# Whole projections in place of halves, and an uneven spread of the maxima, in a fused cross-attention and mixture-of-experts kernel

## The diff under test

Projections are placed whole in place of in halves, at about every second of the places they had: q and k are six products of 512 columns, and v and `oP` are two tiles of six products of 256 columns each, in one turn of the ring. VectorE adds both tiles of an `oP` in one operation, and ScalarE empties a q, k or v bank in one of 512 columns. The maxima of a quad are no longer spread evenly: a group that holds a projection gets a share of 3, any other a share of 7, so one maximum in the former and up to three in the latter. Where a group has only one maximum it goes between the third and the fourth score; a third one goes behind the fourth score. Projections come directly after the maxima, ahead of the other jobs.

```diff
--- before.py
+++ after.py
@@ -35,10 +35,10 @@
 
 AHEAD = 4
 LEAD = 3
-PLAN = [(18, (26, 27, 28, 30), (), (3, 12), (9, 10, 11, 14, 16, 17, 18, 19), ()),
-        (None, (), (4, 5, 6, 7, 9, 10, 11, 12), (7, 16), (18, 19, 20, 22, 23, 24, 25, 27), (13, 14, 15, 16)),
-        (-6, (3, 4, 6, 7), (13, 14, 15, 16, 17, 18, 19, 20), (), (), (8, 10, 11, 12)),
-        (None, (), (), (), (), (8, 10, 11, 12))]
+PLAN = [(18, (26, 28), (), (3, 12), (9, 11, 16, 18), ()),
+        (None, (), (4, 6, 9, 11), (7, 16), (18, 20, 23, 25), (13, 15)),
+        (-6, (3, 6), (13, 15, 17, 19), (), (), (8, 11)),
+        (None, (), (), (), (), (8, 11))]
 
 
 def final(order, *begin):
@@ -67,24 +67,27 @@
         g, t = 32 * b, b + 1
         x, q, v, c, k, o = PLAN[b]
         if b == 0:
-            timed += [(n + 2.2, ("q", 1, n // 2, n % 2)) for n in range(4)] + [(5.5, ("rope", 1, 2))]
+            timed += [(2 * n + 2.2, ("q", 1, n)) for n in range(2)] + [(5.5, ("rope", 1, 2))]
         if x is not None:
             r = 2 if b == 0 else t
             timed += [(g + x + n, ("xn", r, n)) for n in range(QT)] + [(g + x + 6.2, ("xT", r))]
-            timed += [(g + at + 0.2, ("q", r, n // 2, n % 2)) for n, at in enumerate(q)] + [(g + q[-1] + 0.5, ("rope", r, 2))]
-        timed += [(g + at + 0.2, ("v", t, n // 4, n // 2 % 2, n % 2)) for n, at in enumerate(v)]
+            timed += [(g + at + 0.2, ("q", r, n)) for n, at in enumerate(q)] + [(g + q[-1] + 0.5, ("rope", r, 2))]
+        timed += [(g + at + 0.2, ("v", t, n // 2, n % 2)) for n, at in enumerate(v)]
         if k:
             timed += [(g + at + 0.5, ("c", t + 1, n)) for n, at in enumerate(c)]
-            timed += [(g + at + 0.2, ("k", t + 1, n // 4, n // 2 % 2, n % 2)) for n, at in enumerate(k)] + [(g + k[4 * n + 3] + 0.5, ("rope", t + 1, n)) for n in range(2)]
+            timed += [(g + at + 0.2, ("k", t + 1, n // 2, n % 2)) for n, at in enumerate(k)] + [(g + k[2 * n + 1] + 0.5, ("rope", t + 1, n)) for n in range(2)]
         if b > 0:
-            timed += [(g + 2.2, ("oT", b - 1))] + [(g + at + 0.2, ("oP", b - 1, n // 2, n % 2)) for n, at in enumerate(o)]
+            timed += [(g + 2.2, ("oT", b - 1))] + [(g + at + 0.2, ("oP", b - 1, n)) for n, at in enumerate(o)]
     for quad in range(QUADS - 1):
         timed.append((8 * quad + 9.1, ("out", quad)))
     timed += [(GROUPS - 12.8, ("oT0", B - 1)), (GROUPS - 9.5, ("oP0", B - 1))]
+    full = {int(t) for t, j in timed if j[0] in ("q", "k", "v", "oP")}
     for quad in range(1, QUADS):
         first, last = max(8 * (quad - 1) - LEAD, 0), 8 * quad - LEAD
         todo = maxes(quad)[AHEAD if quad == 1 else 0:]
-        timed += [(first + (last - first) * n / (len(todo) - 2), j) for n, j in enumerate(todo[:-2])] + [(last - 0.01, todo[-2]), (last + 0.1, todo[-1])]
+        shares = [3 if g in full else 7 for g in range(first, last)]
+        upto = [sum(shares[:n + 1]) * (len(todo) - 2) / sum(shares) for n in range(len(shares))]
+        timed += [(first + next(i for i, c in enumerate(upto) if c > n + 0.45) + n / 100, j) for n, j in enumerate(todo[:-2])] + [(last - 0.01, todo[-2]), (last + 0.1, todo[-1])]
     timed.sort(key=lambda x: x[0])
     late = 1 + max(int(t) for t, j in timed if j[0] in ("max", "nm", "mxt"))
 
@@ -92,11 +95,13 @@
 
         here = [j for t, j in timed if int(t) == g]
         tops, rest = [[j for j in here if (j[0] == "max") == is_max] for is_max in (True, False)]
+        whole = [j for j in rest if j[0] in ("q", "k", "v", "oP")]
         if g >= late:
             return [("job", ("pair", g)), ("score", 4 * g + 2), ("score", 4 * g + 3), ("weigh", g - 1)] + [("job", j) for j in rest]
-        steps = [("score", 4 * g)] + [("job", j) for j in tops[:1]] + [("score", 4 * g + 1)] + [("weigh", g - 1)] * (g > 0)
-        steps += [("score", 4 * g + 2)] + [("job", j) for j in tops[1:2]] + [("score", 4 * g + 3)]
-        return steps + [("job", j) for j in tops[2:] + rest]
+        fore, tops = (tops[:1], tops[1:]) if len(tops) > 1 else ([], tops)
+        steps = [("score", 4 * g)] + [("job", j) for j in fore] + [("score", 4 * g + 1)] + [("weigh", g - 1)] * (g > 0)
+        steps += [("score", 4 * g + 2)] + [("job", j) for j in tops[:1]] + [("score", 4 * g + 3)]
+        return steps + [("job", j) for j in tops[1:] + whole + [j for j in rest if j not in whole]]
 
     steps = [steps_of(g) for g in range(GROUPS)]
     after = [("moments", 0), ("warm", GROUPS), ("out", QUADS - 1), ("warm", GROUPS + 1), ("oT1", B - 1), ("warm", GROUPS + 2), ("oP1", B - 1, 0), ("tile0", 0), ("oP1", B - 1, 1), ("warm", GROUPS + 3)]
@@ -803,9 +808,9 @@
                                                rec[:, :].rearrange("p (q h e) -> p q h e", q=QT, e=1).to_broadcast([P, QT, 4, DK]),
                                                ALU.mult)
             elif kind == "oP":
-                b, n, i = j[1:]
-                xb = xt[:, QT * b + 2 * n + i, :]
-                last = nc.vector.tensor_tensor(xb, slot[:, columns((i,))], xb, ALU.add)
+                b, n = j[1:]
+                xb = xt[:, QT * b + 2 * n:QT * b + 2 * n + 2, :]
+                last = nc.vector.tensor_tensor(xb, slot.rearrange("p (t d) -> p t d", d=D), xb, ALU.add)
             elif kind == "oP1":
                 b, n = j[1:]
                 xb = xt[:, QT * b + 2 * n:QT * b + 2 * n + 2, :]
@@ -885,9 +890,11 @@
                 for i in j[4:] or range(2):
                     last = product(slot[:, columns((i,))], context(g, slice(P * (2 * n + i), P * (2 * n + i) + P)), weight("v"))
                 return last
-            b, n, i = j[1:]
-            t = 2 * n + i
-            return product(slot[:, columns((i,))], transposed("oT", slice(P * t, P * t + P)), weight("o"))
+            b, n = j[1:]
+            for i in range(2):
+                t = 2 * n + i
+                last = product(slot[:, columns((i,))], transposed("oT", slice(P * t, P * t + P)), weight("o"))
+            return last
 
         def part(slot, k, t, a, c):
 
```

## What the kernel has to compute

```python
B, S, D, H = (4, 512, 256, 16); DK = D // H        # contexts have 1024 tokens
query = split_heads(q @ w_q.T)                     # q = layernorm(x)
key_ = split_heads(k @ w_k.T)                      # k = v = ctx_1024
value = split_heads(v @ w_v.T)
query, key_ = _rope(query), _rope(key_)
scores = jnp.einsum('bhqd,bhkd->bhqk', query, key_) / np.sqrt(DK)
scores = jnp.where(mask[:, None, None, :] == 0, -10000.0, scores)
attn = jax.nn.softmax(scores, axis=-1)
x = jnp.einsum('bhqk,bhkd->bhqd', attn, value)
x = x.transpose(0, 2, 1, 3).reshape(q.shape[0], -1, H * DK) @ w_o.T
...
x = x + _L0_xattn_ref(_layernorm(x), ctx_1024, ctx_1024, mask, w_q, w_k, w_v, w_o)
x = x + _L0_ffn_ref(_layernorm(x), ...)            # self-attention, then 8 experts, 2 of them for each token
```

## The kernel as it stood

| | before |
|---|---|
| median of 3 runs | 771.73 us (770.2 to 773.01) |
| profiled execution | 770.57 us, span 768.8 us |
| TensorE (PE) busy | 694.8 us, 90% |
| VectorE (DVE) busy | 556.8 us, 72% |
| ScalarE (ACT) busy | 494.4 us, 64% |
| GpSimd (POOL) busy | 354.6 us, 46% |
| exponential, `probs<-narrow` 128x512, ScalarE | x492, mean 599 ns |

### One profiled run, no edit

How to read it: one execution, slowest core, us unless ns; L and a number is a source line. 1 busy time by engine, 2 the same in 40 slices (tenths; PEclk the granted TensorE clock), 3 DMA queues, 4 the chain that set the end, 5 groups by cost and what they waited for, 6 DMA issues and landing times. The chain is left out here.

```text
span 768.8 us, 13563 instructions
## 1 busy us (share of the span) xinstructions
PE 694.8 (90%) x4426; PEld 430.5 (56%) x4426; DVE 556.8 (72%) x919; ACT 494.4 (64%) x984; POOL 354.6 (46%) x262
## 2 busy tenths in 40 slices
PE   3288899999999999999999999889977789999996
PEld 2266444444444444444333433767766779889895
DVE  4998787888878788888889962478984336555553
ACT  2032587878777887777787679557653066776763
POOL 4957754954120392459398800000057503544444
PEclk9778899999999999999999999999997889999999
DMA  9675378488575653278877700399258446533321
GB/s 260 215 249 184 123 246 270 131 267 274 179 252 145 175 194 121 86 226 282 253 252 272 261 25 1 94 339 377 28 111 321 105 106 137 81 36 41 36 27 21
DMA packets 59719, 130.73 MB, mean 170 GB/s; under 512 B 8868, under 2 KB 26308, under 8 KB 58196
## 3 DMA queue, kind: packets, MB, share of 16 engines
q1 hardware_dynamic: 33364, 72.86, 28.5%
q0 software_dynamic: 16848, 35.95, 18.5%
q10 hardware_dynamic: 9440, 21.06, 9.2%
HBM read 80.80 MB, written 69.39 MB: 195 GB/s over the span
## 5 line engine op out<-in xcount | busy, mean ns | idle before, releaser
L781 DVE TENSOR_REDUCE mx<-wide 128x2 f32<-128x1024 f32 x256 | 307.1, 1223 | 56.0 <-PE wide L935 54.5
L643 ACT ACTIVATE probs<-narrow 128x512 f32<-128x512 f32 x492 | 265.6, 599 | 74.8 <-PE narrow L974 72.9
L974 PE MATMUL narrow<-qst,kst 51*128 51x512 f32 x492 | 184.9, 448 | 0.8 <-ACT probs L643 0.2
L935 PE MATMUL wide<-kst,qst 49*128 49x512 f32 x512 | 169.7, 455 | 8.8 <-DVE mx L781 6.1
L974 PEld LDWEIGHTS narrow<-qst,kst 51*128 51x128 f32 x492 | 79.1, 185 | 132.9 <-ACT probs L643 53.5
L989 PE MATMUL values<-probs,vaug 128*17 128x512 f32 x1024 | 135.6, 601 | 1.4 <-ACT probs L643 0.8
L1739 POOL DMA_INDIRECT out<-res,token x39 | 60.9, 1563 | 95.8 <-DMA out<-res,token 59.6
L935 PEld LDWEIGHTS wide<-kst,qst 49*128 49x128 f32 x512 | 69.9, 187 | 20.4 <-DVE mx L781 13.0
L1271 POOL DMA_DIRECT2D out<-xt x4 | 5.5, 1375 | 113.8 <-DVE xt L1466 113.8
L1764 ACT ACTIVATE h_hi<-narrow 128x512 fp32r<-128x512 f32 x39 | 23.4, 599 | 42.4 <-PE narrow L1844 42.4
L474 POOL TENSOR_TENSOR turn_b<-turn_a,tab 128x1024 f32<-128x1024 f32 x10 | 24.1, 2409 | 43.8 <-ACT turn_a L637 43.3
(11 more groups left out here) (291 smaller groups left out, 1367.2 us busy)
## 6 DMA issues: line engine op xcount, KB each, us to landing
list_rows<-in_w ACTq DMA_DIRECT2D x56, 342.0 KB, 5.5
kst<-k_pieces SPq DMA_DIRECT2D x14, 784.0 KB
k_pieces<-turn_a SPq DMA_DIRECT2D x16, 512.0 KB, 4.2
w_hi<-w_hi SPq DMA_DIRECT2D x16, 512.0 KB
w_lo<-w_lo SPq DMA_DIRECT2D x16, 512.0 KB
turn_a<-in_w POOLq DMA_DIRECT2D x11, 512.0 KB, 5.5
w_hi<-turn_b POOLq DMA_DIRECT2D x11, 512.0 KB, 2.9
w_lo<-turn_a POOLq DMA_DIRECT2D x11, 512.0 KB, 4.5
```

The source lines that it names most:

```text
L643: nc.scalar.activation(probs[:, n % NP, :], score_bank(n), ACT.Exp, scale=DK ** -0.5).then_inc(exp_done, 1)
L781: last = nc.vector.tensor_reduce(mx[quad % 2][:, qt, :, hp, kh], slot[:, :, :], axis=AX.X, op=ALU.max)
L935: last = nc.tensor.matmul(slot[:, i, :], qst[u % 3][r:r + R_MAX, h, P * qt:P * qt + P], kst[u % 3][r:r + R_MAX, h, 512 * kh:512 * kh + 512 ...
L974: nc.tensor.matmul(score_bank(n), kst[u % 3][r:r + R_ALL, h, P * kt:P * kt + P], qst[u % 3][r:r + R_ALL, h, :], start=True, stop=True).the ...
```

## On the chip

Change in run time: +3.5%.

The changed kernel took 802.72 us in the median (797.04 to 807.46), the kernel before, run beside it, 774.92 us. The ratio is 1.0352, with a 95% interval of 1.0303 to 1.0401: slower by 3.5%, where a gain of 0.4% was forecast. The profiled execution took 801.24 us, its span is 799.4 us.

What follows compares the result with a forecast made beforehand. TensorE was taken to set the pace; 28 pairs of groups at 6.30 or 6.36 us for 6.44 summed to 3.1 us less, reaching the end almost whole. Forecast 768.5 us, range 763.5 to 773.5.

Steps and rivals of the forecast that it cites:

- The cost of a whole projection: On TensorE, a whole q or k product takes 1.58 us, a whole v or output product 1.64 us.
- the 2.31 of the rest: On TensorE, the scores, two maxima and the weighing of a group with half a projection take 2.31 us.
- 3.65 and 3.71: Group time in us with a whole q or k, and with a whole v or output product, one maximum moved out.
- The group next to it: Neighbour group with three maxima needs 2.55 us of TensorE and was kept at 2.65 us.
- idle time of VectorE in the group with one maximum: Expected to carry the neighbour's three maxima, which need 3.67 us of VectorE, with two wide PSUM buffers.
- The rival: VectorE holds the three-maxima group to about 2.95 us; kernel 4 to 5 us slower, 776 us; slower by over 0.3%: 0.17.
- its own pairs of 6.60 and 6.66 us: Group with a whole projection plus three-maxima neighbour at about 2.95 us; the prediction put this pair at 6.6 us.
- A maximum less in the group with the projection: Moving a maximum out of the group with a whole projection takes about 0.24 us of TensorE with it.
- the sum of the prediction: Pairs of groups at 6.30 or 6.36 us for 6.44: 14 x 0.14 + 14 x 0.08 = 3.1 us less.

## Afterwards

### Why the prediction was wrong

The prediction said 768.5 us (763.5 to 773.5) and called a gain likeliest; the changed kernel took 802.7 us, 3.5% more than the kernel before (1.0352, 1.0303 to 1.0401).

**The main cause.** The uneven spread of the maxima is the largest cost, and an order on GpSimd that the change swapped unawares is the second. With the uneven spread three maxima can fall between two weighings, and TensorE then waits for VectorE to free a wide buffer: 3.70 us in place of 2.65. The changed kernel took 1.0352 times the kernel before; with the maxima spread evenly again it was 1.0165 (785.0 us), with the old GpSimd order again 1.0228 (792.0 us), with both 1.0049 (775.2 us, interval 0.9996 to 1.0101). So the spread is worth 1.8 to 1.9%, about 14 us, by either route, and the order 1.2%, 9 to 10 us. The middle two intervals reach 1% to either side and overlap, so the times alone do not say which of the two is larger. The traces do, one execution of each: from the third weighing to the 118th, the stretch behind the slow start of the groups, the changed kernel took 395.1 us, with the even spread 374.3, with the old GpSimd order 383.6, with both 366.1, and the kernel before 365.3. There the spread is worth 17.5 to 20.8 us and the order 8.2 to 11.6. What is left, the whole projections, is within what the runs can resolve.

**The cost of a whole projection: right.** It was put at 1.58 us for q and k and measured at 1.60 (159.86 - 158.26). For v and the output product it was put at 1.64; the intervals with one take 3.94 us, less the 2.31 of the rest 1.63 us. The groups that hold one still took 3.90 and 3.94 us where 3.65 and 3.71 were forecast, because of the maximum taken out of them, below.

**The group next to it: wrong, and this is the step that failed most.** It was kept at 2.65 us although it has three maxima. At full clock it takes 3.70 us wherever the group behind it begins with a maximum. Then three maxima fall between two weighings, three reductions of 1.22 us need 3.67 us, and TensorE can be only two buffers ahead. In the changed kernel PE waited 16 times, 10.3 us in all, for a wide buffer; with an even spread 3 times, 1.1 us. Where the group behind has its only maximum late, after the weighing, the interval stays at 2.65 us (weighings at 123.13 and 125.79).

The prediction reckoned that idle time of VectorE in the group with one maximum would carry the three. That time comes before them, and TensorE goes through the kernel's products in one order: the third maximum waits for a buffer, and the score and the weighing behind it, which need no buffer of that kind, wait as well. The rival was named and sized at 2.95 us for such a group, 776 us for the kernel, 4 to 5 us slower (its own pairs of 6.60 and 6.66 us add up to 5.3). At 3.70 us it is 1.05 us each, 11.5 us in the eleven such intervals from the third weighing on, in the trace with the old GpSimd order and the uneven spread against the one with both parts undone.

The other 6 us between those two traces lie in four intervals, and a backlog of VectorE is not what they show. In two of them TensorE waited 1.52 and 0.96 us for the step that turns a quad's maxima into rows of the queries, small VectorE operations on 128x16 that take about 0.18 us elsewhere. In the changed kernel, VectorE and then POOL:

```profile
165.97 1.23 DVE L786 TENSOR_REDUCE mx<-wide 128x2 f32<-128x1024 f32 x1 [0.21 <-PE wide L942]
167.23 0.19 DVE L790 TENSOR_REDUCE nm<-mx 128x16 f32<-128x32 f32 x1
167.45 0.18 DVE L794 CAST mh<-nm 128x16 fp32r<-128x16 f32 x1
167.66 2.30 DVE L796 TENSOR_TENSOR mh<-nm,mh 128x16 fp32r<-128x16 f32 x1
```

```profile
167.57 2.36 POOL L481 TENSOR_TENSOR turn_a<-turn_a,tab 128x1024 f32<-128x1024 f32 x1
```

VectorE came to the step with no work piled up, and its last small operation ended at 169.96, right behind the GpSimd one that had begun just before it and ended at 169.93. TensorE stood 1.51 us. The kernel before had such a hold too, of 2.06 us (432.11 to 434.17), for 0.91 us of TensorE. The other two intervals are a wait of 1.91 us for the transfer of those rows (1.85 in the changed kernel, where the core's DMA engines were busy all the time, share 1.00 from 392 to 399.5 us; with both parts undone it was 0.84 for the same quad and nobody waited) and the stretch at 1.2 GHz behind it. Both are meetings with work of other engines. The uneven spread moved the jobs in time so that they fell together here; that it must do so is not shown.

**A maximum less in the group with the projection: hardly a saving, where one was credited.** 0.24 us was credited for each. With the maximum put back, the intervals with a whole projection take 3.90 to 3.95 us, as without it. The maximum had been taken from the head of the group, so the interval that ends in that head has one less. Eleven intervals were left with a single maximum; nine of them took what they take with two, and the other two 0.3 to 0.4 us less (2.97 for 3.37 us, 3.54 for 3.89). In eight of the nine it shows what held them: TensorE waited 0.2 to 0.3 us for a bank that ScalarE's exponential had to empty. So nearly all of the credit of 28 x 0.24 us = 6.7 us did not exist. Without it the sum of the prediction, 3.1 us faster, would have been 3.6 us slower. The trace with only the whole projections left shows 0.8 us slower outside the first two intervals. Most of the difference is that a half had cost more where it shared its interval with the transposition of a quad's outputs: 1.00 us (4.08 for 3.08, five times in the kernel before) where it costs 0.57 alone, while a whole projection costs 1.33 to 1.39 us there and 1.25 to 1.29 alone. Single waits of up to 1 us, at other places in each trace, make up the remainder.

**The order on GpSimd: left out.** The prediction went through TensorE, ScalarE and VectorE and not through GpSimd, which was 46% busy in the kernel before. But a job's place in its one order depends on the time that the plan gives it. The turning of one block of keys, about 15 us long, slipped ahead of the splitting of a context chunk, and the k product that reads the chunk came 4.41 us late. With that one time put back the wait is gone, and the two intervals around it cost 7.0 us less in the profiles.

**The clock: pauses cost more than they last.** In the changed kernel TensorE is at 1.2 GHz in four stretches from 140 us on. The first falls at the pause of 4.41 us, the second after a pause of 1.51 us (168.6 to 170.1), the third after one of 1.85 us (397.2 to 399.1), the fourth, at 444.5 us, after one of 1.53 us (441.5 to 443.0). The weighings that follow the first two pauses (at 152.76 and 172.07) took 1.82 and 1.91 us in place of 1.05. With the old GpSimd order put back, 140 to 160 us is at full clock (1.00); with only the spread put back the pause is there (5.41 us) and 140 to 160 us has 0.83; with both, 100 to 490 us has 1.00. There the longest pause was 1.20 us (395.6 to 396.8), and the clock stayed. The Trainium skill says in "TensorE: Matmul & The Clock Gate", section "What's actually happening", that the throttled state is the default and that activity releases it; these traces agree, with the granted clock of 0.87 in 140 to 180 us of the changed kernel, where TensorE paused, and 1.00 there with both parts undone.

**What stays open.** In the first 20 us of the groups the granted clock was 0.94 in the kernel before, 0.71 in the changed kernel, and 0.72 in the one with only the whole projections left. The first two intervals took 4.9 and 3.9 us more in the latter two than before, 1.4 us more with the GpSimd order put back and 2.2 us more with the even spread. Whether the change makes this stretch longer or it differs from execution to execution, one profile of each can't tell. No run kept the uneven spread and placed the third maximum elsewhere, so whether a third maximum can be had without its wait is open too. The part behind the groups took 282.8 us in the changed kernel and 287.9 us before, with the clock again different (0.92 and 0.81 in the slowest 50 us of each). So the profiles' 34.8 us more in the groups became 30.6 us in the span.

### What to carry to other kernels

An average load of 82% on the second engine (VectorE, 16.46 of 20 us in the kernel before) says little about where its jobs may be bunched: between two points that TensorE must pass in order, not more work may lie than the buffers ahead of it and that interval itself can take. Count it from one such point to the next, over the border of the group, and not by group. And when a plan gives jobs their times, write out the order of every engine before and after a change, the idle-looking ones too: a job of 15 us that slips ahead of one of 3.5 us shows in no sum of TensorE's work. Look too at what GpSimd does while VectorE has a short step that TensorE waits for.

### What the runs showed of the hardware

Pauses of TensorE of 1.5 to 1.9 us, in a stretch that is busy otherwise, were followed by a stretch at 1.2 GHz in all five places in the groups behind 100 us of the span: three in the changed kernel, with the next weighing at 1.91 us in place of 1.05 after the first, and two with the old GpSimd order put back (1.52 and 1.91 us), with a granted clock of 0.91 from 160 to 180 us. I had reckoned pauses at their own length.

A VectorE operation of 128x16 that takes 0.18 us when GpSimd is idle took up to 2.30 us while GpSimd was at work. Each time that one of the step that turns the maxima into rows lasted over 0.3 us (31 times in the five traces, behind 95 us), it ended 0.03 to 0.04 us after a GpSimd operation did. The reductions of 128x1024 were not held: 1221 to 1223 ns in the mean of every kernel.

A change of the kind of product costs about 0.1 us on each side: in the kernel before the pair of products that enters a half projection takes 0.34 us before the next starts (262.93 to 263.27), the pair behind it 0.24 us (to 263.51), and the last pair 0.33 us (to 263.84). The Trainium skill says in "TensorEngine Tiling (Array Packing)", section "Key Properties", that changing the tiling mode drains TensorE. The trace agrees in that scores and maxima, which use 51 and 49 rows and start in pairs at one time (157.60 and 157.60 in the changed kernel), lose this time only at the border to products of 128 rows.
